# FFN rows split token-side and transposed by DMA, with unrolled expert loops

## The diff under test

Normalized rows are split before they are transposed: ScalarE writes the high parts and VectorE the low parts of a row into one row of 1024 fp16 values (2 KB, as many bytes as before). SyncE transposes a tile of such rows with one DMA into its place, and stores the same rows to device memory. Gathered blocks hold both parts already, and one DMA on SyncE transposes a block. TensorE no longer transposes rows of the FFN, and the copies and subtractions from PSUM that followed are gone. The expert loops are unrolled, and the second product of a block runs two blocks after the first. Loads of w12 come between the row transposes on SyncE's queue; some early loads move to ScalarE. The router products of groups 1 to 3 move from the first shared part to the second.

```diff
-        xg = work[:, 2048:4096].rearrange("p (s n) -> p s n", s=RING)
-        xgT = ex1[:, 0:1024].bitcast(F16).rearrange("p (s c v n) -> p s c v n", s=2, c=KC, v=2)
+        xg = work[:, 2048:4096].bitcast(F16).rearrange("p (s n) -> p s n", s=RING)
+        xgT = ex1[:, :].bitcast(F16).rearrange("p (s v c n) -> p s v c n", s=RING, v=2, c=KC)
...
+            def rows_out(kind, g, i):
+
+                n, l, t = ROW[kind, g, i], int(kind[1]), g * GT + i
+                slot = ROW_AT[n]
+                sp.wait_ge(row_lo_s, n + 1)
...
+                sp.dma_start_transpose(xTp[:, XT_SLOT[kind, g], :, :, i * P:(i + 1) * P].rearrange("p v c n -> p (v c) n"),
+                                       row_slots[slot]).then_inc(row_T[slot], 16)
+                sp.dma_start(xn_d[l][t * P:(t + 1) * P, :], row_slots[slot]).then_inc(row_out[slot], 16)
+                if kind == "f0":
+                    load_weights(n + 1)
...
+            def blocks_T(l):
+
+                for b in range(NB):
+                    r = b % RING
+                    sp.wait_ge(got_s[r], 16 * (ring_uses(l, b) + 1))
+                    if b >= RING:
+                        sp.wait_ge(egu_s, l * NB + b - RING + 1)
+                    sp.dma_start_transpose(xgT[:, r, :, :, :].rearrange("p v c n -> p (v c) n"), xg[:, r, :]).then_inc(gT_s[r], 16)
...
                 for b in range(NB):
                     if b + RING < NB:
-                        pool.wait_ge(gT_s, l * NB + b + 1)
+                        pool.wait_ge(gT_s[b % RING], 16 * (ring_uses(l, b) + 1))
                         gather(l, b + RING)
                     scatter(l, b)
...
+            def row_high(kind, g, i):
...
+                nc.scalar.activation(row_slots[slot][:, 0:D], xn[:, j % 2, :], ACT.Copy).then_inc(row_hi_s, 1)
...
             def experts(l):
-                block_copy_T(l, 0, 0)
-                with act.Fori(0, NB - 1, 2) as b:
-                    for s in range(2):
-                        block_act(l, b + s, s)
-                        block_copy_T(l, b + (s + 1), 1 - s)
-                block_act(l, NB - 1, 0)
+                for b in range(NB):
+                    block_act(l, b, b % 2)
...
-                    block_gate_up(l, b, s, e)
-                    if not (isinstance(b, int) and b == NB - 1):
-                        block_T(l, b + 1, r)
-                    if e_before is not None:
-                        block_down(l, b - 1, 1 - s, e_before)
...
+                ids = experts_of(0, 4)
+                for b in range(NB + 2):
+                    if b < NB:
+                        block_gate_up(l, b, ids[b])
+                    if b % 4 == 2 and b + 2 < NB:
+                        ids += experts_of(b + 2, min(4, NB - b - 2))
+                    if b == 1:
                         pe.wait_ge(zc_s, NT * (l + 1))
...
+                    if 1 <= b <= NB:
+                        block_h_T(l, b - 1)
+                    if b >= 2:
+                        block_down(l, b - 2, ids[b - 2])
...
+            shared_part(0, 0)
+            shared_part(0, 1, [tiles(0, 1), tiles(0, 2), (), tiles(0, 3)])
...
+            def row_low(kind, g, i):
...
+                ve.tensor_tensor(row[:, D:2 * D], xn[:, LN_AT[kind, g, i] % 2, :], row[:, 0:D], ALU.subtract).then_inc(row_lo_s, 1)
```

More of the change, by code:

```diff
@@ L173, in macaron_kernel @@
         xn_s = sem("xn_ready")
-        xn_out = [sem(f"xn_stored{n}") for n in range(7)]
+        row_hi_s, row_lo_s = sem("row_high_parts"), sem("row_low_parts")
+        row_out = [sem(f"rows_stored{n}") for n in range(7)]
+        row_T = [sem(f"rows_transposed{n}") for n in range(7)]
         tr_s = sem("transposed")
@@ L316, in _ @@
-            n12 = KC * E * 2 * FI
[L317 to L321, removed]
+            def rows_out(kind, g, i):
+                n, l, t = ROW[kind, g, i], int(kind[1]), g * GT + i
+                slot = ROW_AT[n]
+                sp.wait_ge(row_lo_s, n + 1)
+                if i == 0 and g == G - 1:
+                    sp.wait_ge(gu_s, (SH(l, 0) + 1) * 2 * SF)
+                if i == 0 and kind == "f1" and g == G - 2:
+                    sp.wait_ge(qkv_s, 3 * G)
+                sp.dma_start_transpose(xTp[:, XT_SLOT[kind, g], :, :, i * P:(i + 1) * P].rearrange("p v c n -> p (v c) n"),
[3 more added lines that the diff above has]
+                    load_weights(n + 1)
@@ new lines, in load_weights @@
+            def load_weights(tiles):
+                for n, behind in enumerate(BEHIND):
+                    if behind == tiles:
+                        first, end = n * LOAD * PIECE, min((n + 1) * LOAD * PIECE, (KC * E * 2 * FI) - 2 * PIECE)
+                        sp.dma_start(w12[:, 2 * PIECE + first:2 * PIECE + end], w12_in[:, first:end]).then_inc(w12_s[n], 16)
+            def blocks_T(l):
[5 more added lines that the diff above has]
+                    sp.dma_start_transpose(xgT[:, r, :, :, :].rearrange("p v c n -> p (v c) n"), xg[:, r, :]).then_inc(gT_s[r], 16)
@@ L322, in _ @@
+            for g in range(G):
+                for i in range(GT):
+                    rows_out("f0", g, i)
+            n12 = KC * E * 2 * FI
             sp.wait_ge(wlo_s, SMALL)
@@ L331, in _ @@
             sp.dma_start(wo, wo_in).then_inc(attw_s, 16)
-            for l in range(2):
-                for t in range(NT):
-                    load_results(l, t)
+            blocks_T(0)
+            for t in range(NT):
+                load_results(0, t)
+            for g in range(G):
+                for i in range(GT):
+                    rows_out("f1", g, i)
+            blocks_T(1)
+            for t in range(NT):
+                load_results(1, t)
         @block.gpsimd
@@ L491, in shared_part @@
                 high_part(1)
+                if between:
+                    between(l)
                 spread(2 * SF - 1)
@@ L534, in attention @@
                     if i < GT - 1:
-                        copy_T(*beside_softmax(g), i)
+                        beside(*beside_softmax(g), i)
                         copy_T("p", g, i + 1)
@@ L539, in attention, with beside @@
                         exp(g, i + 2)
-                copy_T(*beside_softmax(g), GT - 1)
+                beside(*beside_softmax(g), GT - 1)
+            def beside(kind, g, i):
+                if kind == "a":
+                    copy_T(kind, g, i)
+                else:
+                    row_high(kind, g, i)
             def router_exp(l):
@@ L577, in _ @@
             act.wait_ge(keep_in_s, 16)
-            for i in range(2):
-                copy_T("f0", 0, i)
+            act.wait_ge(x_s[0], 16)
+            act.dma_start(work[:, 0:NONCE], once_in).then_inc(once_s, 16)
+            act.dma_start(raw_sw3, sw3_in).then_inc(sw3_s, 16)
+            for g in range(2, G):
+                act.dma_start(x[:, g * GT:(g + 1) * GT, :], xv[:, g * GT:(g + 1) * GT, :]).then_inc(x_s[g], 16)
+            act.dma_start(bo[:, :], bo_in).then_inc(bo_in_s, 16)
+            for i in range(3):
+                row_high("f0", 0, i)
             high_parts(0, 1)
-            for i in range(2, GT):
-                copy_T("f0", 0, i)
+            row_high("f0", 0, 3)
             high_parts(1, SMALL - 1)
             act.wait_ge(sb2_s, 1)
-            shared_part(0, 0, [("f0", g, i) for g in (1, 2) for i in range(GT)], [("f0", 3, i) for i in range(GT)])
-            router_exp(0)
-            for g in range(1, G):
+            for i in range(2):
+                row_high("f0", 1, i)
+            shared_part(0, 0, [("f0", 1, i) for i in range(2, GT)] + [("f0", 2, i) for i in range(GT)], [("f0", 3, i) for i in range(GT)])
+            shared_part(0, 1, between=router_exp)
+            for g in range(2, G):
                 shared_part(0, g)
@@ L593, in _ @@
                 attention(g)
-            shared_part(1, 0, (), [("f1", 3, i) for i in range(GT)])
-            router_exp(1)
-            for g in range(1, G):
+            for slot in (5, 6):
+                act.wait_ge(row_T[slot], 16 * row_uses(slot, len(ROW_AT)))
+                act.wait_ge(row_out[slot], 16 * row_uses(slot, len(ROW_AT)))
+            shared_part(1, 0, [("f1", 3, i) for i in range(GT)])
+            shared_part(1, 1, between=router_exp)
+            for g in range(2, G):
                 shared_part(1, g)
@@ L638, in router @@
                 tokens = xTp[:, XT_SLOT[kind, g], :, :, i * P:(i + 1) * P]
-                both = lambda c: pe.matmul(o, tokens[:, c, 0, :], rw[:, c, :, :].rearrange("p v n -> p (v n)"), start=(c == 0),
+                both = lambda c: pe.matmul(o, tokens[:, 0, c, :], rw[:, c, :, :].rearrange("p v n -> p (v n)"), start=(c == 0),
                                            stop=(c == KC - 1))
@@ L644, in router, with shared_part @@
                 for c in range(KC):
-                    pe.matmul(o[:, 0:E], tokens[:, c, 1, :], rw[:, c, 0, :], start=False, stop=False)
```

(183 more changed lines are left out.)

177 lines of the change are left out of this document (64 added, 113 removed).

## The computation

```
x = x + 0.5 * ffn(layernorm(x))
x = x + attention(layernorm(x))
x = x + 0.5 * ffn(layernorm(x))

def ffn(x):
    scores = softmax(x @ router_w + router_b) + router_bias   # 16 experts in 4 groups
    keep the best 2 groups, then the best 2 experts in them    # gate = their scores
    y = sum over experts: gate * ((silu(x @ w1 + b1) * (x @ w2 + b2)) @ w3 + b3)   # inner 128
    z = (silu(x @ sw1 + sb1) * (x @ sw2 + sb2)) @ sw3 + sb3                        # inner 256
    return y + z
```

## Where the time went without the edit

| | |
|---|---|
| median time of 3 runs | 738.44 us |
| profiled execution, its time / its span | 738.95 / 737.0 us |
| TensorE busy (share of the span) | 567.8 us (77%) |
| VectorE / ScalarE / GpSimd busy | 501.4 / 230.5 / 331.9 us |
| mean granted clock of TensorE | 0.916 of full |
| TensorE busy from 210 to 250 us (expert loop) | 38.26 of 40 us |
| DMA engines' mean busy share from 0 to 80 us / 210 to 250 us | 0.77 / 0.43 |
| gathers: 94, busy on GpSimd | 97.8 us |
| scatters: 94, busy on GpSimd | 95.4 us |

### Its profile

The page is one execution under the profiler, slowest core; times in us unless marked ns, Lnnn a source line. Parts: engine busy times, 40 slices in busy tenths (PEclk is TensorE's granted clock), DMA queues, the critical chain, the costliest instruction groups (busy, mean ns, idle before and its releaser), DMA issues.

```text
span 737.0 us, 11533 instructions
## 1 busy us (share of the span) xinstructions
PE 567.8 (77%) x3615; PEld 363.2 (49%) x3657; DVE 501.4 (68%) x1031; ACT 230.5 (31%) x457; POOL 331.9 (45%) x296
## 2 busy tenths in 40 slices
PE   2576859449999999718879999888689999999700
PEld 1243323227676767515566756433247676767500
DVE  3988799856666767569797547289526676767557
ACT  1345635132222222203324525342232222222200
POOL 0452426464666666403122130433666666666400
PEclk9899998679999999959989999999899999999955
DMA  9775400032534530073110101100014534530089
GB/s 335 294 274 203 180 0 1 0 128 101 173 111 143 175 119 24 1 285 115 58 58 0 58 1 58 44 14 1 1 42 130 173 110 142 177 117 25 0 328 355
DMA packets 35538, 83.93 MB, mean 114 GB/s; under 512 B 8618, under 2 KB 8746, under 8 KB 34352
## 3 DMA queue, kind: packets, MB, share of 16 engines
q0 software_dynamic: 15040, 33.60, 14.1%
q1 hardware_dynamic: 13408, 37.13, 13.5%
q10 hardware_dynamic: 7056, 12.74, 4.6%
HBM read 61.92 MB, written 37.22 MB: 135 GB/s over the span
## 4 chain that ended last, share of the span: by engine, by line
PE 58%; DVE 19%; issue 7%; DMA 6%; POOL 4%; ACT 3%; another core or an unknown queue 2%; SPq 0%; ACTq 0%; DVEq 0%; POOLq 0%
PE bank L618 16%; PE bank L837 6%; PE bank L838 6%; PE bank L841 6%; PE bank L819 6%; DVE w L952 3%; DVE st L961 2%; DMA work<-y_d 2%; PE bank L738 2%; DMA xT<-y_d 2%; PE bank L780 2%; PE bank L772 2%; POOL shared L348 2%; PE bank L855 2%
## 5 line engine op out<-in xcount | busy, mean ns | idle before, releaser
L372 POOL DMA_INDIRECT y_d<-xT,sidx x94 | 95.4, 1014 | 88.2 <-DVE xT L1210 85.8
L366 POOL DMA_INDIRECT work<-xn_d,gidx x94 | 97.8, 1041 | 36.3 <-issue 26.7
L1202 DVE TENSOR_TENSOR xT<-bank,xT 128x512 f16<-128x512 f32 x94 | 65.0, 692 | 50.1 <-ACT xT L553 50.1
L838 PE MATMUL bank<-w,xT 128*128 x376 | 97.7, 282 | 0.0
L837 PE MATMUL bank<-w,xT 128*128 x376 | 96.9, 281 | 0.0
L618 PE MATMUL bank<-xT,sw 128*128 128x512 f16 x384 | 90.6, 396 | 3.8 <-DVE sw L952 2.2
L549 ACT ACTIVATE xT<-bank 128x128 f32<-128x128 f32 x94 | 26.0, 277 | 196.2 <-PE bank L841 196.2
L341 POOL TENSOR_TENSOR rstd<-veps,mhalf 128x4 f32<-128x4 f32 x12 | 13.4, 1120 | 146.0 <-DVE veps L970 146.0
L618 PE MATMUL bank<-w,xT 128*128 x282 | 76.2, 379 | 1.7
L1210 DVE COPY xT<-bank 128x512 f32<-128x512 f32 x94 | 64.0, 681 | 2.8 <-PE bank L618 2.8
L1188 DVE TENSOR_TENSOR xT<-xT,bank 128x128 f32<-128x128 f32 x94 | 27.1, 288 | 53.8 <-ACT xT L549 53.8
(11 more groups left out here) (183 smaller groups left out, 1107.0 us busy)
## 6 DMA issues: line engine op xcount, KB each, us to landing
w<-w_in SPq DMA_DIRECT2D x7, 1024.0 KB, 6.8
xT<-y_d SPq DMA_DIRECT2D x14, 512.0 KB, 9.1
xn_d<-xn ACTq DMA_DIRECT2D x22, 256.0 KB, 2.1
shared<-y_d SPq DMA_DIRECT2D x10, 512.0 KB, 4.5
x<-x_in SPq DMA_DIRECT2D x4, 1024.0 KB, 12.3
work<-y_d SPq DMA_DIRECT2D x8, 512.0 KB, 10.7
out<-x ACTq DMA_DIRECT2D x16, 256.0 KB, 5.5
w<-w_in SPq DMA_DIRECT2D x1, 3584.0 KB, 11.9
```

Source lines behind the costliest of these rows:

```text
L366: pool.indirect_dma_start(xg[:, s, :], None, xn_d[l][:, :], bass.IndirectOffsetOnAxis(ap=gidx[:, b:b + 1], axis=0), bounds_check=last_toke ...
L372: pool.indirect_dma_start(y_d[l][:, :], bass.IndirectOffsetOnAxis(ap=sidx[:, b:b + 1], axis=0), yo[:, s, :], None, bounds_check=last_resul ...
L838: pe.matmul(o, xgT[:, s, c, 0, :], weights(c, 1), start=False, stop=False)
L1202: ve.tensor_tensor(xgT[:, s, :, 1, :], bank[s][:, :].rearrange("p (c n) -> p c n", c=KC), xgT[:, s, :, 0, :], ALU.subtract).then_inc(glo_s, 1)
```

## Measured

The edit cost 20.2% of the run time.

The changed kernel takes 889.12 us (median of 4 runs, 885.78 to 891.84) against 739.45 us for the kernel before in the same comparison: a ratio of 1.2023, with a 95% interval of 1.1965 to 1.2082. It is 150 us slower. The profiled execution has a span of 889.2 us.

The account below looks back on a forecast made before the run. TensorE was taken to bound the expert loops, with GpSimd close behind after the change. The sum 738.4 - 45 - 7 + 6 + 4 = 696 us gave a forecast of 697 us, 8 times in 10 between 670 and 735.

Parts of the forecast that it names:

- TensorE sets the pace before, and its 2.92 us a block lose the 0.44 us of the fp32 transposes: Expert loops: TensorE bounds a block at 2.92 us; removing its four fp32 transposes (0.44 us) leaves about 2.48 us.
- The new transposes are hidden by the ring of four blocks: Expert loops: the ring of four blocks hides each DMA transpose's 2 to 2.5 us, except for filling before each loop.
- 2 to 2.5 us for a transpose of 256 KB: SyncE's queue: estimated time of one DMA transpose, from a plain 256 KB store landing 2.1 us after issue.
- The strongest way to the other side: Expert loops: DMA transposes pass at no better than 3.5 us, 38 us slower, about 775 us; slower overall had chance 0.15.
- 2.6 us a block, a gain of 45 us: Both expert loops: 46 blocks each go from 3.09 to 2.6 us a block, 45 us less.
- GpSimd's part: Expert loops: gather and scatter of 1.03 and 1.02 us plus 0.30 us of issue, 2.35 us a block, close behind TensorE.
- 7 us less in attention: Row tiles: 16 groups of TensorE transposes of the second FFN, beside a busy TensorE, go at 0.44 us each.
- 4 us more at the start: Start: transposes queued behind loads of 1 MB and router products later than before cost 4 us.
- 6 us for filling: Before each of the two expert loops, DMA transposes add about 3 us of filling, 6 us in all.

## Afterwards

### Why the prediction was wrong

The main cause of the 150 us is the length of a round trip against the number of blocks in it. The change put a second DMA behind every gather, and moved the second product, and with it the scatter, one block later. GpSimd issues the gather of block b+5 behind the scatter of block b, and that scatter waits for a product that comes after the first product of block b+2. So a trip of 13 to 14 us (gather 3.5, transpose 4.1 to 4.4, then products, copy, scatter and gaps) carried 3 blocks: 4.44 us a block in place of 3.09, 124 us in both expert loops. With each gather issued one scatter earlier the kernel took 808.59 us and the loops 3.50 to 3.56 us a block; with two scatters earlier 764.74 us and 3.11 to 3.16 us. Nothing else was touched, and 124 of the 150 us came back, 119 of them in the loops. With the second product put back to one block after the first, and the gathers left as they were, the kernel took 802.61 us.

Point by point:

- *TensorE sets the pace before, and its 2.92 us a block lose the 0.44 us of the fp32 transposes.* The first half was right. The second was sound for TensorE alone, whose blocks came as close as 2.39 us where nothing held them (with copies in place of the transposes and the gathers two scatters earlier, from 281.58 to 293.54 us), but it is no longer what sets the pace: in the changed loop TensorE stood for 4.85 us at a time for a transpose, in a stretch with a granted clock of 0.80.
- *The new transposes are hidden by the ring of four blocks.* This is the step that failed. Four buffers are there, but a buffer helps only from the moment a gather into it is issued, and the order on GpSimd issues it only behind a scatter. Four buffers were counted where the order lets 3 blocks travel. The diff held all of it: the order of gather and scatter is unchanged, and the second product moves from b - 1 to b - 2.
- *2 to 2.5 us for a transpose of 256 KB.* It was 3.5 us to landing in the median. With plain copies of the same bytes (2.7 us to landing) in the changed order the kernel still took 865.68 us, so this term alone explains about 23 us.
- *The strongest way to the other side: transposes pass at no better than 3.5 us, about 775 us.* The direction was right, the mechanism was not the one that acted: the same transposes passed every 3.1 us once the gathers were issued earlier. That 3.5 us came out as the median time to landing is luck: no row had shown it, and it was meant as the time between two transposes. The price was also too low, since it knew a rate and no round trip.
- *2.6 us a block, a gain of 45 us.* With the gathers two scatters earlier the loops are still as long as before (3.11 to 3.16 us a block), so the gain does not come. With copies in place of the transposes as well they reach 2.71 to 2.74 us: the transposes cost 0.40 us a block even with the round trip mended. Between 180 and 260 us the DMA engines' share was 0.97 to 1.01 with the transposes and 0.75 to 0.79 with copies; whether this share or the longer way of a block is what costs stays open. GpSimd's part had been put at 2.35 us by one gap of 0.30 us; there is one before each of its two DMAs, and 1.02 + 1.03 + 0.30 + 0.31 = 2.66 us, so 2.6 us could not be held while GpSimd issues both. With copies 68 of the 94 scatters waited for nothing but this gap.
- *7 us less in attention, 4 us more at the start, 6 us for filling.* Outside the loops 26 us were lost in place of 3 us. From the last first product of the first loop to the shared part of the second FFN it went from 150.9 to 164.8 us, 13.9 us more: the chain of waits there has entries of 3.1 to 3.3 us each for transposes of row tiles, and TensorE, which takes its products in order, waited 15.6 us for them at the router products (from 374 to 538 us), where the kernel before waited 3.7 us at its own (306 to 457 us). From that shared part to its third group it was 6.7 us more (46.0 to 52.7 us), where the routing starts behind ScalarE's and GpSimd's work for the second group. The start lost 5.9 us (first block at 169.5 in place of 163.6 us). These are read from the traces; no run takes them apart.

The entries for row tiles, from the chain of waits of the changed kernel in attention:

```profile
445.14 1.20 DVE shared L951 x2
447.66 3.26 DMA xT<-shared
451.37 1.89 PE bank L773 x8
...
479.36 1.57 DVE shared L951 x2
482.24 3.27 DMA xT<-shared
485.93 1.57 PE bank L773 x8
```

The kernel before has the matmuls of that product in 0.89 to 0.95 us for each eight of them when TensorE had not stood; here the first eight after a wait take 1.57 to 1.89 us.

The Trainium skill's page "Advanced Engine Details and Errata", section "X-Bar Transpose (TRN2)", says that transpose DMAs are as fast as regular ones, and expects about 90% of a copy's bandwidth. This case's traces don't agree for tiles of 128 x 1024 fp16 within on-chip memory beside gathers and scatters: 3.5 us against 2.7 us to landing, and a DMA share of 0.97 to 1.01 at 199 to 229 GB/s against one of 0.75 to 0.79 at 249 to 255 GB/s with copies.

### What to carry to other kernels

Before you call a latency hidden by a ring of buffers, walk the trip from the issue of one load to the issue of the load that it lets go, along every queue that issues in order, and divide its length by the blocks in it; here some 13.3 us over 3 blocks, and not 4 buffers, set the pace. When a change puts the use of a block later, move its loads forward by as many blocks: here two places in GpSimd's order were worth 124 us. And don't put a hop at nothing because its wait is hidden: with the gathers early, a transpose in place of a copy still cost 0.40 us a block.

### What the runs showed of the hardware

- In the changed kernel a transpose of 128 x 1024 fp16 values by DMA held SyncE's queue for 1.23 us and landed 3.0 us after its issue at the least, 3.5 us in the median; with plain copies in their place, a copy between the same tiles landed 2.2 us after its issue at the least and 2.7 us in the median.
- The transposes moved through the engines in many more and smaller packets, 141675 under 512 B against 43916, as the pages' DMA lines show, of the changed kernel and then of the one with copies for the blocks. By queue q1's share, 33.7% of 889.2 us and 26.7% of 863.2 us, a transpose took about (299.7 - 230.5) / 94 = 0.74 us more of all 16 engines than a copy of the same bytes, an estimate. At the 334 GB/s that the engines moved in the first slice of the changed kernel, 256 KB would take about 0.8 us of them, so by this estimate a transpose took nearly twice as much as a copy.

```profile
DMA packets 168607, 117.13 MB, mean 132 GB/s; under 512 B 141675, under 2 KB 141803, under 8 KB 167409
...
q1 hardware_dynamic: 149584, 75.03, 33.7%
```

```profile
DMA packets 82878, 117.12 MB, mean 136 GB/s; under 512 B 43916, under 2 KB 44044, under 8 KB 81680
...
q1 hardware_dynamic: 63856, 75.02, 26.7%
```

- GpSimd stood 0.30 to 0.31 us before each of its indirect DMAs, even when nothing was waited for, so a gather and a scatter of 1.03 and 1.02 us took about 2.66 us a pair where nothing held them. In the kernel before, the scatter's gap was hidden in the waits for VectorE.
